# Adding a layer's constant row on Pool instead of DVE, in the node stage of a two-layer graph network

## The chip, the cores and the metric

The kernel runs on one core of one Trainium2 chip. The metric is the device time of one execution in microseconds. The engines are named as in the profile: PE (TensorE), DVE (VectorE), ACT (ScalarE), POOL (GpSimd) and SP (SyncE, which here only issues DMAs).

## The reference

Inputs are 50000 nodes with 256 features and 12500 edges. A first graph network (three layers) is added to x, and a second one, with quaternion-like linear maps, is applied to the result. Cut to what the change touches:

```python
h = jnp.maximum(_layernorm(x, axis=-1), 0.0)
x = x + _L0_gnn_ref(h, src, dst, thetas, phis, gammas, betas)
h = jnp.maximum(_layernorm(x, axis=-1), 0.0)
x = x + _L1_gnn_ref(h, edge_index, edge_type, ...)
# at the end of _L1_gnn_ref:
#   h_out = clifford_linear(h_hc + h_agg, upd_w, upd_b)
```

For a node without outgoing edges the first network yields one constant row, the same for all such nodes. The stage over all nodes therefore computes, for every row, xp = x + constant, its layer norm and relu h, and out = xp + h times the update matrix + the update's bias. Later stages replace and add to the rows that have edges.

## The kernel before

The program is a sequence of stages on one core: setup, counting and sorting of the edges, three layers with scans over the sorted edges, all_nodes (L1282), messages and add_messages. Between stages all engines meet at a barrier.

all_nodes works on chunks of 512 rows (4 rows of 256 f32 on each of 128 partitions, G = 4), 98 chunks in all (TURNS), one per turn. Each engine runs its own list of steps by the helper staged (L76): in step s it calls each of its functions for chunk s plus a fixed lead, in the order in which they are written, and an instruction that waits holds back all that is behind it on that engine. The leads are:

- SP (L1342): load(s+4), store_relations(s), store(s). load waits until the store of the chunk six before has landed (xs has six slots). store waits for results(s) of DVE.
- POOL (L1370): relations(s+2), keep_gate(s). relations casts 128 edge types (L1359), waits for that cast, and issues an indirect DMA that gathers 128 rows of the relation table (L1362). keep_gate copies one column (L1368). Six slots, written out by SP in store_relations (L1340). This work is for the stage after.
- DVE (L1496): scales(s+2), add_constant(s+3), statistics(s+3), results(s). add_constant (L1467, two instructions) writes x plus the constant row to the tile h_d, which has three slots; statistics are L1474 and L1478, scales L1485 and L1486, and results (L1493) adds the product in PSUM to the chunk in xs, in place.
- ACT (L1403): transposed(s+1), which copies the transposes from PSUM (L1396), normalise(s+2) (L1388, in place in h_d), root(s+3) (L1401).
- PE (L1437): turn_h(s+1), eight transposes (L1418), and products(s): two short matmuls that put down the constant row and bias (L1429), and eight products, recorded as sixteen (L1432).

The slot of h_d for chunk c is free once turn_h(c-3) is done. At the start DVE builds the constant row cb and its bf16 parts (L1445 to L1459) and signals cb_ready. The constant row is added to PSUM by the matmul with pick and terms, so that results needs only x itself.

Of the kernel before, what the change touches and what calls it, by code (L numbers as in the profile page):

```python
# [7 lines left out]
ALU = mybir.AluOpType  # L8
# [67 lines left out]
def staged(eng, total, slots, *steps, chain=None, counts=(), peel=0):  # L76

    ahead = max(a for a, _ in steps)  # L80

    def at(s):
        for a, step in steps:
            if 0 <= s + a < total:
                step(s + a, (s + a) % slots, (s + a) // slots)

    loops = (total - ahead - peel) // slots - 1
    for s in range(-ahead, slots):
        at(s)
    with eng.Fori(0, loops) as i:  # L90
        if chain:
            chain.loop(i, sum(counts) * slots)
        for u in range(slots, 2 * slots):
            for a, step in steps:
                step(i * slots + (u + a), (u + a) % slots, i + (u + a) // slots)
        if chain:
            chain.end(loops)
    for s in range((loops + 1) * slots, total):
        at(s)


def settle(eng, m):

    eng.sem_inc(m.settled, 1)  # L104
# [1177 lines left out]
def all_nodes(nc, m):  # L1282
# [5 lines left out]
    TURNS = -(-N // ROWS)  # L1288
    XS = 6
    xs = sb("xs", [P, XS, G, D], F32)  # L1290
    h = sb("h_d", [P, 3, G, D], F32)
# [3 lines left out]
    cb = used_up[:, 2 * G * D:2 * G * D + 2 * 2 * D].rearrange("p (w g k) -> p w g k", w=2, g=2)  # L1295
# [11 lines left out]
    c_ready, c_ps, cb_ready, mv_ready, std_ready, ln_ready, dve_own = (  # L1307
        sem(n) for n in ("c_ready", "c_ps", "cb_ready", "mv_ready", "std_ready", "ln_ready", "dve_own"))
    xp_ready, hT_ready, res_ready, h_ready, out_ps = (
        Signal(sem(n), 1) for n in ("xp_ready", "hT_ready", "res_ready", "h_ready", "out_ps"))  # L1310
    hT_ps = Signal(sem("hT_ps"), 2)
    loaded = [sem(f"loaded{q}") for q in range(XS)]
    stored = [sem(f"stored{q}") for q in range(XS)]
    SLOTS = XS
# [10 lines left out]
    with nc.Block() as block:  # L1325
        @block.sync
        def _(sp):
            def load(c, q, turn):
                sp.wait_ge(stored[q], turn * 16)
                sp.dma_start(xs[:, q, :, :], m.x[bass.ds(at(c), ROWS), :].rearrange("(p g) k -> p g k", g=G)).then_inc(loaded[q], 16)  # L1330

            def store(c, q, turn):
                if isinstance(c, int) and c == TURNS - 1:
                    sp.wait_ge(stored[(c - 1) % XS], ((c - 1) // XS + 1) * 16)
                sp.wait_ge(res_ready.sem, res_ready.done(c))
                sp.dma_start(m.out[bass.ds(at(c), ROWS), :].rearrange("(p g) k -> p g k", g=G), xs[:, q, :, :]).then_inc(stored[q], 16)

            def store_relations(t, q, turn):
                sp.wait_ge(rel_in[q], (turn + 1) * 16)
                sp.dma_start(m.relations[bass.ds(t * P, P), :], rel[q][:, 0:D]).then_inc(rel_out[q], 16)  # L1340

            staged(sp, TURNS, SLOTS, (4, load), (0, store_relations), (0, store), peel=1)  # L1342
            for t in range(TURNS, TILES):
                store_relations(t, t % SLOTS, t // SLOTS)
            for q in range(SLOTS):
                sp.wait_ge(rel_out[q], len(range(q, TILES, SLOTS)) * 16)
            for q in range(XS):
                sp.wait_ge(stored[q], len(range(q, TURNS, XS)) * 16)

        @block.gpsimd  # L1350
        def _(g):
            g.sem_inc(gate_kept.sem, gate_kept.ahead)

            def relations(t, q, turn):

                g.wait_ge(rel_out[q], turn * 16)
                g.wait_ge(gate_kept.sem, gate_kept.free(t, SLOTS))
                settle(g, m)
                g.tensor_copy(rel_of[:, q:q + 1], m.meta[:, bass.ds(t, 1), M_TYPE]).then_inc(rel_of_ready, 1)  # L1359
                g.wait_ge(rel_of_ready, t + 1)  # L1360
                settle(g, m)
                g.indirect_dma_start(out=rel[q][:, :], out_offset=None, in_=m.rel_table,  # L1362
                                     in_offset=bass.IndirectOffsetOnAxis(ap=rel_of[:, q:q + 1], axis=0)).then_inc(rel_in[q], 16)

            def keep_gate(t, q, turn):
                g.wait_ge(rel_in[q], (turn + 1) * 16)
                settle(g, m)
                g.tensor_copy(m.gates[:, bass.ds(t, 1)], rel[q][:, D:D + 1]).then_inc(gate_kept.sem, 1)  # L1368

            staged(g, TURNS, SLOTS, (2, relations), (0, keep_gate))  # L1370
            for t in range(TURNS, TILES):
                relations(t, t % SLOTS, t // SLOTS)
                keep_gate(t, t % SLOTS, t // SLOTS)
# [65 lines left out]
        @block.vector  # L1439
        def _(v):  # L1440
            chain = Chain(v, dve_own)
            v.sem_inc(xp_ready.sem, xp_ready.ahead)
            v.sem_inc(res_ready.sem, res_ready.ahead)
            v.wait_ge(c_ps, 1)
            v.memset(terms[:, :], 0.0)  # L1445
            v.memset(pick[:, :], 0.0).then_inc(zeroed, 1)
            for n in range(2):
                v.tensor_copy(cb[:, 0, n, :], ps[:, 4, 0:D])
            chain(v.tensor_tensor(cb[:, 1, 0, :], ps[:, 4, 0:D], m.updb[:, :], ALU.add))
            v.wait_ge(zeroed, 1)  # L1450
            chain(v.tensor_copy(parts[:, 0, :], cb[:, 1, 0, :]))
            chain(v.tensor_sub(rest[:, 0, :], cb[:, 1, 0, :], parts[:, 0, :]))
            chain(v.tensor_copy(parts[:, 1, :], rest[:, 0, :]))
            chain(v.tensor_sub(rest[:, 1, :], rest[:, 0, :], parts[:, 1, :]))
            chain(v.tensor_copy(parts[:, 2, :], rest[:, 1, :]))
            for k in range(3):
                v.memset(pick[32 * k:32 * k + 1, :], 1.0)
                last = v.tensor_copy(terms[32 * k:32 * k + 1, :], parts[32 * k:32 * k + 1, k, :])
            last.then_inc(cb_ready, 1)  # L1459
            v.wait_ge(cb_ready, 1)  # L1460

            def add_constant(c, q, turn):
                v.wait_ge(loaded[q], (turn + 1) * 16)
                v.wait_ge(hT_ps.sem, hT_ps.free(c, 3))
                xp = h[:, q % 3, :, :]
                for b in range(2):
                    last = v.tensor_tensor(xp[:, 2 * b:2 * b + 2, :], xs[:, q, 2 * b:2 * b + 2, :], cb[:, 0, :, :], ALU.add)  # L1467
                last.then_inc(xp_ready.sem, 1)

            def statistics(c, q, turn):  # L1470
                v.wait_ge(xp_ready.sem, xp_ready.done(c))
                xp, q = h[:, q % 3, :, :], q % 2
                for n in range(G):
                    last = v.bn_stats(stats[:, n, :], xp[:, n, :])  # L1474
                chain(last)
                settle(v, m)
                for n in range(G):
                    last = v.bn_aggr(mv[:, q, n, :], stats[:, n, :])  # L1478
                last.then_inc(mv_ready, 1)

            def scales(c, q, turn):
                q = q % 2
                v.wait_ge(h_ready.sem, h_ready.free(c, 2))
                v.wait_ge(std_ready, c + 1)
                chain(v.reciprocal(rstd[:, q, :], std[:, :]))  # L1485
                v.scalar_tensor_tensor(nmr[:, q, :], mv[:, q, :, 0], -1.0, rstd[:, q, :], ALU.mult, ALU.mult).then_inc(ln_ready, 1)  # L1486

            def results(c, q, turn):
                v.wait_ge(out_ps.sem, out_ps.done(c))
                v.wait_ge(xp_ready.sem, xp_ready.done(c))  # L1490
                for b in range(2):
                    half = xs[:, q, 2 * b:2 * b + 2, :]
                    last = v.tensor_tensor(half, ps[:, 4 + 2 * (q % 2) + b, :].rearrange("p (g k) -> p g k", g=2), half, ALU.add)  # L1493
                last.then_inc(res_ready.sem, 1)

            staged(v, TURNS, SLOTS, (2, scales), (3, add_constant), (3, statistics), (0, results), chain=chain, counts=(1, 0, 1, 0))  # L1496


def add_messages(nc, m):
# [144 lines left out]
```

## Time and profile before

| | us |
|---|---|
| median of 3 runs | 2558.85 |
| lowest and highest | 2554.04, 2568.37 |
| the profiled execution's own time | 2556.77 |
| its span | 2555.0 |
| PE busy over the span | 1925.8 (75%) |
| DVE busy | 1961.8 (77%) |
| ACT busy | 1142.0 (45%) |
| POOL busy | 1315.1 (51%) |

The profile is of one execution. Its shares are means over ten stages; the stage over all nodes lies between about 1405 and 1898 us, some 493 us or a fifth of the span. A time of an instruction is its duration in nanoseconds; a wait is the time an engine sat idle before an instruction, with what ended it. SPq rows are the times in which SP issued a DMA, and landing is counted from there.

### The profile page before, as it was taken

Reading aid. Unit: us, or ns where it says so; the run is one execution under the profiler, and the core shown is the slowest. Engines: PE = TensorE matmul, PEld = TensorE weight load, DVE = VectorE, ACT = ScalarE, POOL = GpSimd, SP = SyncE. Lnnn points to the kernel's source line nnn. Section 1 sums busy time; section 2 is a strip of 40 time slices with the busy share of each in tenths; the row PEclk is TensorE's granted clock in tenths of the full one; section 3 lists DMA queues with packets and bytes.
Section 4 is the critical chain, followed back from the end, with each engine's and each line's share of the span. In section 5 each row is a group of like instructions: output and inputs, shape, how many; then the busy total and the mean of one; then the engine's idle time right before and its main releaser. Section 6 shows DMA issues by size and latency. Waiting matters only on the chain. (4 is left out here: it accounts for less than half of the span.)

```text
span 2555.0 us, 47806 instructions
## 1 busy us (share of the span) xinstructions
PE 1925.8 (75%) x10616; PEld 1581.7 (62%) x10616; DVE 1961.8 (77%) x6240; ACT 1142.0 (45%) x2705; POOL 1315.1 (51%) x1723
## 2 busy tenths in 40 slices
PE   3758787885770978868787799999977777757673
PEld 2347676774450657756676688888856666646553
DVE  3967777774992978989698899999969999953441
ACT  0024444443550764456444567677645555521110
POOL 0046666673765337733576333333326777736665
PEclk8979999998555999989999899999989999988876
DMA  2024344344330334423343688888853444427664
GB/s 56 0 77 131 131 131 129 128 138 98 98 93 3 103 107 86 90 69 115 93 89 73 209 276 277 275 274 277 276 200 120 141 142 144 143 100 138 130 129 73
DMA packets 223435, 342.46 MB, mean 134 GB/s; under 512 B 45337, under 2 KB 169966, under 8 KB 223386
## 3 DMA queue, kind: packets, MB, share of 16 engines
q1 hardware_dynamic: 168986, 225.61, 28.3%
q0 software_dynamic: 54400, 116.32, 17.9%
q8 instruction: 16, 0.26, 0.0%
q14 instruction: 33, 0.27, 0.0%
HBM read 186.04 MB, written 158.05 MB: 135 GB/s over the span
## 5 line engine op out<-in xcount | busy, mean ns | idle before, releaser
L1432 PE MATMUL banks<-upd,wt 128*128 128x256 f32 x1568 | 356.1, 380 | 0.0
L1432 PEld LDWEIGHTS banks<-upd,wt 128*128 128x128 f32 x1568 | 299.2, 191 | 50.3 <-issue 0.3
L819 PE MATMUL banks<-big,wt 128*128 (+1 forms) x1600 | 239.7, 283 | 67.7 <-DMA rows<-projected,pidx 67.2
L935 DVE TENSOR_TENSOR_SCAN back_vals<-back_same,back_carry,back_vals 128x256 f32<-128x256 bf16 x300 | 268.7, 937 | 6.8 <-DVE back_carry L940 0.2
L819 PEld LDWEIGHTS banks<-big,wt 128*128 128x128 f32 x1600 | 212.8, 194 | 89.2 <-issue 61.7
L736 POOL DMA_INDIRECT rows<-projected,pidx x200 | 207.1, 1035 | 64.8 <-issue 53.2
L1586 PE MATMUL banks<-big 128*128 128x256 f32 x600 | 169.6, 452 | 71.9 <-DVE big L1609 71.9
L1552 POOL DMA_INDIRECT out<-big,idx_a x100 | 162.5, 1625 | 114.7 <-DMA out<-big,idx_a 52.1
L1041 PE MATMUL banks<-wt,xc_p 128*128 128x256 f32 x800 | 200.4, 395 | 20.7 <-ACT xc_p L1011 19.3
L1388 ACT ACTIVATE h_d<-h_d,nmr_d,rstd_d 128x256 f32<-128x256 f32 x392 | 202.5, 594 | 0.5 <-DVE nmr_d L1486 0.5
L1586 PEld LDWEIGHTS banks<-big 128*128 128x128 f32 x600 | 137.5, 232 | 103.9 <-issue 37.1
L672 PE MATMUL banks<-wt,hT 128*128 128x256 f32 x800 | 183.6, 382 | 0.0
L1041 PEld LDWEIGHTS banks<-wt,xc_p 128*128 128x128 f32 x800 | 147.4, 194 | 55.8 <-issue 39.1
L997 POOL COPY big<-xc_p 128x512 f32 (+1 forms) x100 | 75.6, 756 | 191.6 <-ACT xc_p L1011 191.6
L1359 POOL CAST rel_of<-meta 128x1 int32 (+1 forms) x100 | 41.4, 414 | 242.6 <-DMA relations<-rel 228.2
L672 PEld LDWEIGHTS banks<-wt,hT 128*128 128x128 f32 x800 | 148.2, 190 | 18.1
L780 ACT ACTIVATE junk_f<-masked 128x256 bf16<-128x256 f32 x300 | 121.2, 407 | 69.7 <-DVE masked L879 69.7
L775 ACT ACTIVATE turned<-banks 128x512 f32<-128x512 f32 x100 | 59.7, 597 | 183.0 <-PE banks L821 183.0
L1474 DVE BATCH_NORM_STATS2 stats_d<-h_d 128x6 f32<-128x256 f32 x392 | 137.7, 414 | 3.4
L864 DVE TENSOR_TENSOR_SCAN big<-same,big,summed 128x256 f32 (+1 forms) x200 | 139.0, 738 | 0.1
L1362 POOL DMA_INDIRECT rel<-rel_table,rel_of x100 | 96.9, 969 | 79.4 <-POOL rel_of L1359 79.4
L523 POOL DMA_INDIRECT sorted_edges<-row,place x100 | 99.1, 991 | 71.9 <-DVE row L591 41.9
(233 smaller groups left out, 4918.2 us busy)
## 6 DMA issues: line engine op xcount, KB each, us to landing
xs<-in_x SPq DMA_DIRECT2D x98, 512.0 KB, 4.1
out<-xs SPq DMA_DIRECT2D x98, 512.0 KB, 2.9
projected<-rows_p SPq DMA_DIRECT2D x100, 256.0 KB, 2.1
rows<-sorted_edges SPq DMA_DIRECT2D x50, 256.0 KB
relations<-rel SPq DMA_DIRECT2D x100, 128.0 KB, 3.9
ld<-sorted_edges SPq DMA_DIRECT2D x50, 256.0 KB
ld<-relations SPq DMA_DIRECT2D x50, 256.0 KB
messages<-res SPq DMA_DIRECT2D x50, 256.0 KB, 2.2
```

The costliest lines, as they stand in the source:

```text
L672: last = pe.matmul(ps[:, 2, u * D:u * D + D], hT[:, n, u * P:u * P + P], m.wt[:, 0, n // 2, n % 2, :], start=(n == 0), stop=(n == 3))
L736: g.indirect_dma_start(out=rows[:, 2 * q + u, :], out_offset=None, in_=m.projected, in_offset=bass.IndirectOffsetOnAxis(ap=pidx[:, q, u:u ...
L780: last = a.activation(junk[:, q % 2, h, :], masked[:, q % 2, h, :], ACT.Square, accum_out=m.sums[:, 1, h, bass.ds(c, 1)])
L819: pe.matmul(o[:, u * P:u * P + P], m.wt[:, l, 1, kh, h * P:h * P + P], m.feat[:, kh, bass.ds(c * CW + (1 + u * P), P)], start=(kh == 0), s ...
L864: last = v.tensor_tensor_scan(m.feat[:, h, bass.ds(c * CW + 1, CW)], same, values, m.feat[:, h, bass.ds(c * CW, 1)], ALU.mult, ALU.max)
L935: last = v.tensor_tensor_scan(f, self.same[:, q, ::-1], f, self.carry[:, 1 - q, h, :], ALU.mult, ALU.max)
L1041: last = pe.matmul(ps[:, q, u * D:u * D + D], xc[:, q, kh, u * P:u * P + P], m.wt[:, l, 0, kh, :], start=(kh == 0), stop=(kh == 1))
L1388: last = a.activation(row, row, ACT.Relu, bias=nmr[:, q, n:n + 1], scale=rstd[:, q, n:n + 1])
L1432: last = pe.matmul(ps[:, 4 + 2 * q + n // 2, (n % 2) * D:(n % 2) * D + D], hT[:, q, n, kh * P:kh * P + P], m.upd[:, kh, :], start=False, s ...
L1474: last = v.bn_stats(stats[:, n, :], xp[:, n, :])
L1552: g.indirect_dma_start(out=m.out, out_offset=bass.IndirectOffsetOnAxis(ap=idx[:, q, u:u + 1], axis=0), in_=sums[:, q, u, :], in_offset=Non ...
L1586: last = pe.matmul(ps[:, BANKS * q + u // 2, (u % 2) * D:(u % 2) * D + D], equal[:, q, w, u * P:u * P + P], rows[:, q, w, :], start=(w == ...
```

## The change

DVE's function add_constant becomes one of Pool. On Pool it is the first function in each step, with a lead of 4 in place of 3; Pool first waits for cb_ready. The signal xp_ready, which says that the sum is in h_d, is now given by Pool. DVE keeps the other three functions in their order and with their leads.

```diff
         @block.gpsimd
         def _(g):
             g.sem_inc(gate_kept.sem, gate_kept.ahead)
+            g.sem_inc(xp_ready.sem, xp_ready.ahead)
+            g.wait_ge(cb_ready, 1)
+
+            def add_constant(c, q, turn):
+                g.wait_ge(loaded[q], (turn + 1) * 16)
+                g.wait_ge(hT_ps.sem, hT_ps.free(c, 3))
+                xp = h[:, q % 3, :, :]
+                for b in range(2):
+                    last = g.tensor_tensor(xp[:, 2 * b:2 * b + 2, :], xs[:, q, 2 * b:2 * b + 2, :], cb[:, 0, :, :], ALU.add)
+                last.then_inc(xp_ready.sem, 1)
...
-            staged(g, TURNS, SLOTS, (2, relations), (0, keep_gate))
+            staged(g, TURNS, SLOTS, (4, add_constant), (2, relations), (0, keep_gate))
...
         @block.vector
         def _(v):
             chain = Chain(v, dve_own)
-            v.sem_inc(xp_ready.sem, xp_ready.ahead)
...
-            def add_constant(c, q, turn):
-                v.wait_ge(loaded[q], (turn + 1) * 16)
-                v.wait_ge(hT_ps.sem, hT_ps.free(c, 3))
-                xp = h[:, q % 3, :, :]
-                for b in range(2):
-                    last = v.tensor_tensor(xp[:, 2 * b:2 * b + 2, :], xs[:, q, 2 * b:2 * b + 2, :], cb[:, 0, :, :], ALU.add)
-                last.then_inc(xp_ready.sem, 1)
...
-            staged(v, TURNS, SLOTS, (2, scales), (3, add_constant), (3, statistics), (0, results), chain=chain, counts=(1, 0, 1, 0))
+            staged(v, TURNS, SLOTS, (2, scales), (3, statistics), (0, results), chain=chain, counts=(1, 1, 0))
```

## Rows read from the trace of the kernel before

**Rows 1.** One stretch of the stage: length, busy us (instructions), clock, DMA share, GB/s.
```profile
core 0: us, PE busy (x) PEld busy (x) DVE busy (x) ACT busy (x) POOL busy (x), PEclk, DMA share, GB/s
1750.00:1800.00 50.00, 50.00 (x277) 43.50 (x276) 47.43 (x150) 34.50 (x73) 16.45 (x32) 1.00 0.82 277
```

**Rows 2.** Timeline of the stage's tail: start, duration, instruction, [idle before <-releaser].
```profile
1888.61 1.29 DVE L1493 TENSOR_TENSOR xs<-banks,xs 128x512 f32<-128x512 f32 x2 [3.47 <-PE banks L1432]
...
1892.49 1.29 DVE L1493 TENSOR_TENSOR xs<-banks,xs 128x512 f32<-128x512 f32 x2 [2.60 <-PE banks L1432]
```

**Rows 3.** Timeline of one steady turn and the start of the next.
```profile
1645.73 1.04 PE L1418 MATMUL banks<-ident,h_d 128*128 128x128 f32 x8
...
1646.61 0.59 PE L1429 MATMUL banks<-terms_d,pick_d 128*128 128x512 bf16 x2
...
1647.39 0.33 SPq L1336 DMA_DIRECT2D out<-xs  x1
...
1647.78 2.07 ACT L1388 ACTIVATE h_d<-h_d,nmr_d,rstd_d 128x256 f32<-128x256 f32 x4
1647.93 0.35 SPq L1330 DMA_DIRECT2D xs<-in_x  x1
...
1648.75 1.41 DVE L1474 BATCH_NORM_STATS2 stats_d<-h_d 128x6 f32<-128x256 f32 x4
...
1650.49 1.04 PE L1418 MATMUL banks<-ident,h_d 128*128 128x128 f32 x8
...
1650.69 1.29 DVE L1493 TENSOR_TENSOR xs<-banks,xs 128x512 f32<-128x512 f32 x2
...
1652.01 0.33 SPq L1336 DMA_DIRECT2D out<-xs  x1
...
1652.18 1.29 DVE L1467 TENSOR_TENSOR h_d<-xs,wt 128x512 f32<-128x512 f32 x2
...
1653.51 1.41 DVE L1474 BATCH_NORM_STATS2 stats_d<-h_d 128x6 f32<-128x256 f32 x4
```

**Rows 4.** Timeline of the start: first store, the load behind it, the addition of its chunk.
```profile
1433.13 0.35 SPq L1336 DMA_DIRECT2D out<-xs  x1
...
1433.52 0.43 SPq L1330 DMA_DIRECT2D xs<-in_x  x1
...
1438.06 1.29 DVE L1467 TENSOR_TENSOR h_d<-xs,wt 128x512 f32<-128x512 f32 x2
```

**Rows 5.** SP's loads by line; landings: the first load's, those from 1600 to 1700.
```profile
L1330 SPq DMA_DIRECT2D xs<-in_x x98: 351/355/1182, 1405.9 to 1871.3; - x98
DMA to landing us min/median/max: 3.3/3.3/3.3
DMA to landing us min/median/max: 3.9/4.1/4.5
```

**Rows 6.** Waits from 1500 to 1800 us: total, times, longest.
```profile
POOL rel_of L1359 <- DMA relations<-rel: 150.8, 64, 3.0
DVE h_d L1467 <- DMA xs<-in_x: 0.4, 2, 0.2
```

**Rows 7.** The moved instruction, by line: ns min/median/max, first and last start.
```profile
L1467 DVE TENSOR_TENSOR h_d<-xs,wt x196: 679/690/705, 1412.5 to 1876.5; 128x512 f32<-128x512 f32 x196
```

**Rows 8.** Pool's instructions by line, its wait for the cast, DVE's small instruction of messages.
```profile
L1125 POOL TENSOR_TENSOR hg<-hg,ld x50: 1263/1496/1562, 1909.0 to 2255.8; 128x512 f32<-128x512 f32 x50
L1131 POOL TENSOR_TENSOR xb<-wt,updb x100: 721/736/1184, 1904.1 to 2255.1; 128x256 f32<-128x256 f32 x100
L1359 POOL CAST rel_of<-meta x100: 174/366/744, 1406.1 to 1877.4; 128x1 int32 x90, 128x1 int32<-128x1 f32 x10
POOL rel L1362 <- POOL rel_of L1359: 50.0, 63, 0.8
L1362 POOL DMA_INDIRECT rel<-rel_table,rel_of x100: 960/966/1212, 1407.1 to 1878.3; - x100
L1264 DVE SCALAR_TENSOR_TENSOR nmr_m<-mv_m,rstd_m x50: 160/554/595, 1907.3 to 2253.4; 128x2 f32<-128x2 f32 x50
```

## The prediction

> **What bounds the kernel now.** I read the page first, only to see where the changed stage lies: between about 1405 and 1898 us of a 2555.0 us span. Then I read the stretches of 50 us each; of the eight from 1450 to 1850 us, alike but for a few tenths, one stands in [rows 1]: TensorE is busy 50.00 of 50 us at a granted clock of 1.00 (its level of 2.4 GHz), DVE 47.4, ScalarE 34.5, Pool 16.5, and the 16 DMA engines 0.82 of the time at 275 GB/s. So two engines are candidates, and the shares don't say which of them sets the pace, nor whether something else stands directly behind.
>
> The tail answers the first question. When no transposes are left, one turn's products follow the last ones after 3.88 us (DVE's result additions start at 1888.61 and 1892.49, and before them DVE sits idle for 3.47 and 2.60 us) [rows 2]. Within the stage the transposes of L1418 start at 1645.73 and the first product of the same turn starts 0.88 us later, at 1646.61 [rows 3]. 3.88 + 0.88 = 4.76 us, and the turns come every 4.76 us (transposes at 1645.73 and 1650.49) [rows 3]. TensorE's own work is thus the whole turn, whether DVE is full or idle. **TensorE is the bound; taking work from DVE cannot make the turn shorter.**
>
> The second question is what is nearly late. A ring runs through SP and DVE, and the order of the queues fixes it. SP's step s issues load(s+4), the store of the relations, and store(s), which waits for results(s). So load(s+5) goes out right behind store(s). DVE's step s+2 holds scales(s+4), add(s+5), statistics(s+5) and only then results(s+2), which releases store(s+2) and, right behind it, load(s+7). The ring therefore takes two turns, 9.52 us. The first turns show that the pairing is this one: after five loads at the start the sixth is issued at 1433.52, behind the first store at 1433.13, and DVE's addition of chunk 5 starts at 1438.06 [rows 4]. In the steady stretch: load issued at 1647.93, addition at 1652.18, that is 4.25 us later [rows 3], while the landing takes 3.9 to 4.5 us, median 4.1 [rows 5]. DVE waits for a load in two turns only, 0.4 us in all [rows 6], but the data comes hardly a tenth of a us before it is taken. The ring's parts, from [rows 3]: landing 4.1; addition to start of statistics 1.33 (1652.18 to 1653.51); statistics and aggregation up to the results' start 1.94 (1648.75 to 1650.69); results up to the store's issue 1.32 (1650.69 to 1652.01); store to next load 0.54 (1647.39 to 1647.93). Sum 9.23 us, or 4.62 a turn: **0.3 us of slack in two turns.**
>
> **The change part by part.** Removed from DVE: two additions of 128x512 f32 a turn, 690 ns each [rows 7], 1.29 us for the pair. DVE has no wait that this removes, and TensorE doesn't wait for DVE: worth 0 in the steady turns. The cover is TensorE's 4.76 us of work.
>
> Added to Pool: the same pair. The only Pool instruction of this kernel with this shape and two SBUF inputs is L1125: 1263 ns at least, 1496 median, 1562 at most; L1131 at half the width takes 736, and pairs of it run back to back [rows 8]. L1125's median comes from a stage where DVE runs scans beside it, which this stage hasn't got. I take the lower figure, 2 x 1.26 = 2.52 us, and keep 2 x 1.50 = 3.00 for the upper bound. Below 1.26 there is no row.
>
> The new ring: the addition is now first in Pool's step, chunk s+5 in step s+1, and waits for that load's landing. "Four turns ahead" doesn't help, since load(s+5) goes out no earlier than before. DVE's statistics(s+5) still come in its step s+2 ahead of results(s+2), and now wait for Pool. Queued behind that wait on DVE are the aggregation, results(s+2) and scales(s+5); behind results(s+2) stand SP's store and the next load. The other wait of the addition, for transposes of chunk c-3, is over when turn s+2's transposes are: they ended about 5 us before the landing [rows 3], so it costs nothing. New sum: 4.1 landing + 0.05 hand-over + 2.52 + 0.06 hand-over to DVE + 1.94 + 1.32 + 0.54 = 10.53 us in two turns, **5.27 us a turn instead of 4.76, +0.505 us**. (The hand-overs are estimates, from the 0.03 to 0.15 us between an end and a dependent start in [rows 3].) The slack of 0.3 us per ring is used up first; the addition costs 1.2 us more.
>
> How many turns: the ring is closed from load 5 (1433.52, [rows 4]) to load 97, the last, at 1871.3 [rows 5]: 92 turns, 437.8 us, 4.76 each. 92 x 0.505 = 46.5 us. After the last load the tail is unchanged: TensorE's remaining turns (21.2 us up to the last results at 1892.49 [rows 2]).
>
> Bounds of the ring: a load issued with nothing ahead of it lands in 3.3 us [rows 5]; then 9.73, 4.87 a turn, +10 us. With a landing of 4.5 [rows 5] and 3.00 us of additions it is 11.41, 5.71 a turn, +87 us; each end alone gives 5.47 or 5.51 (+65, +69). I stay at 4.1, since a store of 512 KB still goes out 0.54 us ahead of every load and its data is moved first.
>
> The start: DVE's first addition begins at 1412.5 [rows 7], and the first statistics wait for it. On Pool it takes 1.23 us longer: +1.2 us. Afterwards DVE isn't held by additions 1 to 3 (1.33 us each), which could give back up to 4.0 us; but scales and normalisation of chunk 0 stay late and TensorE's first transposes hang on them, so I count +1.2 and keep -2.8 as the other end.
>
> Moved past on Pool: its casts, gathers and gate copies now stand behind the addition, and wait for cb_ready at the start. Per turn: cast 0.19 (an estimate from its least 174 ns) + 0.80 idle for its own result (50.0 us in 63 waits) + gather issue 0.96 + gate copy, of one column like the cast, 0.19 = 2.14 us [rows 8], plus 2.52: 4.66 us and gaps. Before, Pool waited 2.4 us a turn for relation stores (150.8 us in 64 waits) [rows 6]; that cover goes. It fits into 5.27 us. The relations of chunk s+3 go out in the same Pool step, two turns ahead of SP's store of them; if a gather takes as long as a load to land, 4.1 us [rows 5], it is late by nothing.
>
> DVE's nmr (L1486) reads two SBUF operands while Pool adds. In the stage of messages the like instruction L1264 takes 554 ns median against 160 at least. Pool's cast, beside DVE's additions now, shows the reverse: 366 median, 744 at most, 174 at least [rows 8]. The Trainium skill, SBUF — State Buffer, Who interferes with whom, says that a DVE instruction with two SBUF inputs and a GpSimd instruction that reads SBUF block each other for a whole instruction; by that rule the trace agrees, and one addition of Pool could hold nmr. Price by rows: nmr 1.26 us later. Its ring is reciprocal and nmr 0.36 (an estimate, twice the 160 ns and a gap), block 1.26, normalisation 2.07, transposes 0.88, products 3.88, results 1.29 and 0.2 for hand-overs: 9.94 in two turns, 4.97 a turn, under 5.27: 0 us in the sum.
>
> Sum against the profiled execution's own 2556.77 us (span 2555.0, 1.77 around it; it lies 0.1% below the median 2558.85): + 46.5 + 1.2 = **2604.5 us, I say 2604**, +1.9%.
>
> **The rivals.** (B) *The ring opens and Pool or TensorE is the bound.* If the load lands at 3.3 to 3.5 us once the DMA engines are less full, the ring is 4.87 to 4.97, and Pool's 4.66 + 0.15 for three hand-overs is 4.81. For it: 0.82 DMA share leaves traffic that might thin out. Against: the store ahead of the load is there in every turn, and landings of the steady stretch spread by 0.4 us only. At 4.81: 92 x 0.05 + 1.2 = +6; about 2563; at 4.87, 2568.
>
> (C) *The port blocks twice.* If nmr is held by both additions of a turn, the second ring is 9.94 + 1.26 = 11.2, 5.60 a turn: 92 x 0.84 + 1.2 = +78, 2635. Against: L1264's 554 ns is less than one L1131; it gets in between two of them. A dearer addition (3.00) has nearly the same effect, 2627.
>
> (D) *Faster: DVE's line is the bound.* DVE goes in order without waits, 47.4 of 50 us [rows 1]; were TensorE only stretched by it, each turn would give back something. It decides if TensorE's passes can be closer than 4.76, for over 0.5% by 0.14 us, 4.62. The tail's 3.88 + 0.88 with DVE idle speaks against it. What remains is the start, -2.8: 2554, which is no change by measurement.
>
> **How the numbers follow.** Ring as forecast (with its single bounds, 2568 to 2627) 0.74; B 0.16; C 0.06; D 0.04. A measurement of this kernel tells about 0.5% (13 us) from no change. Faster: 0.02, half of D. Same: the other half of D, and nearly all of B, 0.16 together. Slower: forecast, C and the rest of B, 0.82. The range reaches from 2566, within B, to 2630, above the dearer addition and short of C.
>
> **What the changed profile would show.** Right: a turn of 5.2 to 5.3 us; TensorE busy about 45 of 50 us, with waits; Pool's L1125-like addition at 1.26 us, released by the load; DVE's statistics waiting over 1 us a turn for Pool; DVE near 33 of 50; load landing still 4.1. B: landing below 3.6, or Pool without a wait and a turn at 4.8 to 4.9. C: L1486 above 1 us, and ScalarE's normalisation waiting for it with TensorE behind. D: a turn of 4.7 us or less. Wrong altogether would be a load whose landing no longer follows its store, or a Pool addition far off 1.26 us.

## The result and the profile after

The changed kernel takes 2620.74 us (median of 4 runs, 2614.2 to 2629.7), the one before 2559.61 us (4 runs). The ratio is 1.0238, with a 95% interval of 1.0193 to 1.0283: **slower by 2.4%**, 61 us. The interval excludes no change; whether the loss is above 2% it leaves open. Forecast were 2604 us, +1.9%. The profiled execution took 2629.7 us (span 2627.7), the longest of the four.

First the stretches that answer to [rows 1] (busy us and instructions of each engine, granted clock, DMA share, GB/s):

```profile
1600.00:1650.00 50.00, 46.40 (x244) 38.01 (x243) 34.77 (x112) 32.00 (x67) 35.41 (x48) 1.00 0.75 243
1750.00:1800.00 50.00, 46.43 (x249) 38.36 (x248) 33.80 (x117) 32.03 (x68) 36.02 (x49) 1.00 0.76 245
```

DVE fell from 47.4 to 33.8 us and Pool rose from 16.5 to 36.0. No engine is full now: TensorE has 46.4 of 50 us at the same clock. Something that is no single engine sets the turn. Next the loads, stores and additions by line (ns min/median/max, first and last start), with the landing of the loads from 1600 to 1700 us, which answer to [rows 5, 7]:

```profile
L1330 SPq DMA_DIRECT2D xs<-in_x x98: 351/355/565, 1414.2 to 1934.4; - x98
L1336 SPq DMA_DIRECT2D out<-xs x98: 332/332/349, 1443.5 to 1957.3; - x98
L1361 POOL TENSOR_TENSOR h_d<-xs,wt x196: 1254/1271/1289, 1420.8 to 1940.2; 128x512 f32<-128x512 f32 x196
DMA to landing us min/median/max: 4.1/4.2/4.3
```

I take a kernel's turn from its stores: (last start - first start) / 97. After it is (1957.3 - 1443.5) / 97 = **5.30 us**; before, the first store starts at 1433.13 [rows 4] and the last at 1893.86 in the timeline, 4.75. Now one turn, to be laid beside [rows 3]:

```profile
1642.17 0.35 SPq L1330 DMA_DIRECT2D xs<-in_x  x1
...
1646.47 2.50 POOL L1361 TENSOR_TENSOR h_d<-xs,wt 128x512 f32<-128x512 f32 x2 [0.69 <-DMA xs<-in_x]
...
1647.01 0.33 SPq L1336 DMA_DIRECT2D out<-xs  x1
...
1647.55 0.35 SPq L1330 DMA_DIRECT2D xs<-in_x  x1
...
1649.00 1.40 DVE L1475 BATCH_NORM_STATS2 stats_d<-h_d 128x6 f32<-128x256 f32 x4 [1.24 <-POOL h_d L1361]
...
1650.86 1.26 DVE L1494 TENSOR_TENSOR xs<-banks,xs 128x512 f32<-128x512 f32 x2
...
1651.89 2.50 POOL L1361 TENSOR_TENSOR h_d<-xs,wt 128x512 f32<-128x512 f32 x2 [0.82 <-DMA xs<-in_x]
...
1652.29 0.33 SPq L1336 DMA_DIRECT2D out<-xs  x1
1652.83 0.35 SPq L1330 DMA_DIRECT2D xs<-in_x  x1
```

This is the ring, a closed chain in which each step waits for the one before, and the last releases the next load. Load at 1642.17, Pool's addition 4.30 us later and at once on the landing; statistics at 1649.00, 2.53 later; results at 1650.86, 1.86 later; store at 1652.29, 1.43 later; the next load but one at 1652.83, 0.54 later. The sum is 10.66 us in two turns, 5.33 a turn. From load 5, behind the first store (1443.92), to load 97 (1934.4) it is 490.5 us for 92 turns, the same 5.33.

The waits from 1500 to 1800 us (total, times, longest), beside [rows 6]:

```profile
DVE stats_d L1475 <- POOL h_d L1361: 81.4, 53, 2.8
...
POOL h_d L1361 <- DMA xs<-in_x: 40.1, 45, 2.0
ACT h_d L1398 <- DVE nmr_d L1487: 31.9, 49, 1.3
...
PE banks L1428 <- ACT h_d L1398: 21.6, 32, 2.3
...
DVE xs L1494 <- PE banks L1442: 1.7, 2, 0.9
```

DVE waits for Pool, Pool for the load. Beside it, new, ScalarE waits for nmr and TensorE for ScalarE: L1487 takes 612 ns at the median and 1325 at most, where Pool's addition is running. But the last row says how far that reaches: results wait for the products in 2 of 56 turns only, 1.7 us in all, so a late normalisation hardly ever holds the store. The tail is new too (timeline from the last gather on):

```profile
1956.88 0.96 POOL L1372 DMA_INDIRECT rel<-rel_table,rel_of  x1 [0.79 <-POOL rel_of L1369]
1957.35 0.33 SPq L1336 DMA_DIRECT2D out<-xs  x1
1957.72 4.13 SPq L1340 DMA_DIRECT2D relations<-rel  x2
1961.66 0.18 POOL L1378 COPY gates<-rel 128x1 f32<-128x1 f32 x1 [3.82 <-DMA rel<-rel_table,rel_of]
...
1971.18 0.06 DVE L922 MEMSET back_carry<- 128x2 f32 x1 [13.91 <-PEq L185]
```

The same place in the kernel before, from Pool's last instruction of the stage to the next stage's first on DVE:

```profile
1882.14 0.18 POOL L1368 COPY gates<-rel 128x1 f32<-128x1 f32 x1 [2.85 <-DMA rel<-rel_table,rel_of]
...
1893.86 0.33 SPq L1336 DMA_DIRECT2D out<-xs  x1
...
1898.66 0.06 DVE L922 MEMSET back_carry<- 128x2 f32 x1 [4.88 <-PEq L185]
```

Pool has lost the lead that it had built with the gathers. The last gather starts at 1956.88, before it was at 1878.3 [rows 8], 15 us ahead of the last store; the last relation store now comes at 1961.5, and the next stage's first DVE instruction at 1971.2, 13.8 us after the last store's issue in place of 4.8.

**Where the time went**, from first load to the next stage: 557.0 us (1414.2 to 1971.2) against 492.8 (1405.9 to 1898.7), +64.2. Of it 52.7 lie between loads 5 and 97, 2.1 between the first load and the first store, 0.4 between last load and last store, 9.0 behind the last store. The stages ahead differ by 8.3 us between these two executions, though nothing in them changed; those behind by 0.2.

### The profile page after: what moved, and what is told of

The parts are those of the page before. It is cut to its first block and busy times, and to the rows that moved or that the text cites. A ratio compares the mean times of both kernels' runs of the same rounds, so it can differ in the third digit from the quotient of the medians.

```text
span 2627.7 us, 47700 instructions
## 1 busy us (share of the span) xinstructions
PE 1946.8 (74%) x10616; PEld 1581.9 (60%) x10616; DVE 1877.1 (71%) x6044; ACT 1143.3 (44%) x2705; POOL 1530.4 (58%) x1919
## 5 line engine op out<-in xcount | busy, mean ns | idle before, releaser
L1361 POOL TENSOR_TENSOR h_d<-xs,wt 128x512 f32<-128x512 f32 x196 | 244.8, 1270 | 97.7 <-DMA xs<-in_x 72.9
L736 POOL DMA_INDIRECT rows<-projected,pidx x200 | 207.3, 1036 | 65.3 <-issue 52.7
L1428 PE MATMUL banks<-ident,h_d 128*128 128x128 f32 x784 | 107.3, 281 | 52.4 <-ACT h_d L1398 38.3
```

Of the source, the lines that this page charges most:

```text
L736: g.indirect_dma_start(out=rows[:, 2 * q + u, :], out_offset=None, in_=m.projected, in_offset=bass.IndirectOffsetOnAxis(ap=pidx[:, q, u:u ...
L1361: last = g.tensor_tensor(xp[:, 2 * b:2 * b + 2, :], xs[:, q, 2 * b:2 * b + 2, :], cb[:, 0, :, :], ALU.add)
```

## The experiments

Three theories of what makes the turn longer. **1, the load ring**: as above. **2, Pool's occupancy**: two additions, cast, gather issue and copy fill the turn. **3, the port**: nmr is held by Pool's additions, so normalisation and transposes are late. "Ratio" is against the kernel before, run on the same chip. Where Pool adds, it also holds the longer tail, 4 to 10 us or up to 0.4%, so the turn is the sharper measure of the ring.

### Cast ahead of the additions

```diff
-            staged(g, TURNS, SLOTS, (4, add_constant), (2, relations), (0, keep_gate))
+            staged(g, TURNS, SLOTS, (2, cast), (4, add_constant), (2, relations), (0, keep_gate))
```

> The changed kernel with Pool's cast of the edge types put ahead of the addition in each step, so that the 0.80 us that Pool sat idle for its own cast is covered by the addition: Pool's work falls from 4.6 to 3.8 us a turn. Theory 1 (load ring): Pool's addition starts at the landing as before, the turn stays at 5.2 to 5.35 us, time 2605 to 2622 (a little below 2620, since 22 of 98 additions did not wait for a load). Theory 2 (Pool's occupancy): the turn falls to 4.8, time 2567. Theory 3 (nmr held): unchanged, 5.3.

Ratio 1.0222 (1.0194 to 1.0251), turn (1933.5 - 1424.0) / 97 = 5.25 us. Pool's 0.80 us of idling for its cast is gone from its waits, and the turn is shorter by 0.05. Theory 2 falls as the main cause.

### The load one chunk earlier, in the changed kernel and in the one before

```diff
-            staged(sp, TURNS, SLOTS, (4, load), (0, store_relations), (0, store), peel=1)
+            staged(sp, TURNS, SLOTS, (5, load), (0, store_relations), (0, store), peel=1)
```

> The changed kernel with SP's load one chunk further ahead: load(s+5) is issued in SP's step s, before store(s), and waits only for the landing of store(s-1). Theory 1 (the ring load, landing, Pool's addition, statistics, results, store, next load sets the turn of 5.33 us): the load now goes out some 2.4 us earlier, the ring opens, the turn falls to 4.76 to 4.85 us and the time to 2556 to 2570 us, against 2620. Theory 2 (Pool's own work of 4.6 us a turn and its gaps is the bound): Pool does the same, the turn stays near 5.3 and the time near 2615. Theory 3 (nmr is held by Pool's additions, so normalisation and transposes are late): nothing of that changes, the turn stays near 5.3.

> The kernel before with the same earlier load as e1. Theory 1: the ring there has 0.3 us of slack in two turns and TensorE sets the 4.76 us, so no change, 2555 to 2563. If loads did limit it, it would be faster by up to 5 us. It also shows whether the earlier load costs anything by itself.

Both miss. The changed kernel goes to 1.0405 (1.0375 to 1.0436), turn 5.71; the kernel before to 1.0505 (1.0466 to 1.0544), turn 6.09. The timeline of SP's queue, changed kernel with the earlier load:

```profile
1644.01 0.35 SPq L1330 DMA_DIRECT2D xs<-in_x  x1
1644.57 0.33 SPq L1340 DMA_DIRECT2D relations<-rel  x1
1645.16 0.33 SPq L1336 DMA_DIRECT2D out<-xs  x1
1649.76 0.35 SPq L1330 DMA_DIRECT2D xs<-in_x  x1
1650.31 0.33 SPq L1340 DMA_DIRECT2D relations<-rel  x1
1650.84 0.33 SPq L1336 DMA_DIRECT2D out<-xs  x1
```

With six slots the load of s+5 waits for the landing of store(s-1), and store(s) stands behind it on SP. The store now goes out 1.15 us behind a load and 0.59 us behind the 128 KB of the relations, and lands after 4.4 to 4.8 us, where in the changed kernel, 4 to 5 us behind the load ahead of it, it took 2.9. So SP has a ring of one turn: landing 4.60 (1645.16 to 1649.76), then 1.08 to the next store, 5.68 us. In the kernel before with the earlier load the store lands after 4.9 us at the median, and the same ring gives 6.0. I had reckoned with a landing of 2.9 and so with a wait that is over before the store is due. These runs say nothing between the theories; they show that another ring stands a few tenths of a us away.

### Results ahead of the statistics

```diff
-            staged(v, TURNS, SLOTS, (2, scales), (3, statistics), (0, results), chain=chain, counts=(1, 1, 0))
+            staged(v, TURNS, SLOTS, (2, scales), (0, results), (3, statistics), chain=chain, counts=(1, 0, 1))
```

> The changed kernel with DVE's results(s) ahead of statistics(s+3) in each step, so that the store no longer stands behind the wait for Pool. Theory 1 (load ring): the ring now spans three turns (10.7 us, 3.6 a turn) and opens; the turn falls to 4.76 to 4.9, time 2556 to 2575. Theory 2 (Pool's occupancy): stays at 5.3, 2615. Theory 3 (nmr held): statistics come later in the step and scales right after, so the turn stays at 5.3 or grows.

Ratio 1.0404 (1.0375 to 1.0433), turn 5.73: a miss of theory 1's forecast. The waits from 1500 to 1800 us name what took over:

```profile
ACT std_d L1411 <- DVE mv_d L1479: 130.5, 52, 3.1
DVE xs L1494 <- PE banks L1442: 95.5, 52, 2.6
```

DVE now waits for the products before it takes the statistics, and the normalisation of chunk s+3, its transposes and products(s+2) follow from them: in its timeline results start at 1644.92, statistics at 1646.12, the normalisation at 1649.25, the transposes at 1651.37; the results that wait for their products start at 1656.38, 11.46 us after the results from which the chain started, over two turns: 5.73 a turn, as measured. This ring exists only in this order. The run is inconclusive for the load ring.

### Half of the load's bytes

```diff
+                rows = G if isinstance(c, int) and c < XS else G // 2
-                sp.dma_start(xs[:, q, :, :], m.x[...][...]...
+                sp.dma_start(xs[:, q, 0:rows, :], m.x[...][:, 0:rows, :]...
```

> The changed kernel; from chunk 6 on SP loads only two of a chunk's four rows, so half of the load's bytes (the other two rows are left as they were in the slot). Everything else is the same. Theory 1 (load ring): the load lands some 0.8 us earlier, the ring falls from 10.68 to 9.9 us, the turn from 5.33 to 4.95, the time by 35 us against the changed kernel, to a ratio of 1.009 against before. Theory 3 (normalisation late through nmr) and any bound within the engines: no change, ratio 1.02.

This kernel leaves out two of the four rows of each load from chunk 6 on, so its result is wrong; its work on the engines is the same. Ratio 1.0123 (1.0087 to 1.0159), turn (1913.5 - 1432.5) / 97 = 4.96 us; 4.95 was forecast. The landings from 1600 to 1700 us:

```profile
DMA to landing us min/median/max: 3.3/3.3/3.6
```

No engine's work changed, only the landing of the loads, by 0.9 us, and the turn fell by 0.34. (The relation stores land sooner too, 3.1 us at the median for 3.9, but in neither kernel does Pool or DVE wait for them from 1500 to 1800 us.) That is theory 1 and not 2 or 3. In two turns 0.68 of the 0.9 us came back; some of Pool's additions then no longer wait for a load (from 1646.36 to 1651.11, 4.75 us, Pool runs through), so the second limit is reached.

### A signal after each of Pool's additions, without and with the early cast

```diff
-                last.then_inc(xp_ready.sem, 1)
+                    last.then_inc(first_ready if b == 0 else xp_ready.sem, 1)
...
+                    if n == 0:
+                        v.wait_ge(first_ready, c + 1)
+                    if n == 2:
+                        v.wait_ge(xp_ready.sem, xp_ready.done(c))
```

> The changed kernel with a signal of its own after the first of Pool's two additions, so that DVE's first two statistics start while Pool does the second: 0.70 us less between landing and the end of the statistics. Theory 1 (load ring): the ring falls from 10.68 to 9.98, the turn from 5.33 to 4.99, the time by 31 us against the changed kernel, ratio 1.010 against before. Theory 3 (nmr held): Pool adds as long as before, nmr is held as before, ratio stays at 1.02.

> e11 and e4 together: the changed kernel with a signal after each of Pool's two additions, and the cast ahead of them. e11's turn was 5.08 us where its ring gives 4.99, and Pool's work of 4.75 us a turn was near. Theory 1 (load ring, with Pool's occupancy as a second limit close behind): 4.99 to 5.0 a turn, ratio 1.012. If the rest over the ring has another cause, 5.08 and 1.017 as in e11.

Ratio 1.0169 (1.0127 to 1.0211) and turn 5.08 without the cast moved, 1.0127 (1.0088 to 1.0166) and 4.97 with it. The first missed its forecast (4.99, ratio 1.010) by 0.09 us a turn; the second met its own. The ring's 4.99 is met once Pool's 0.80 us is out of the way. The same cast gave 0.05 us where the ring stood at 5.3: Pool's occupancy is the limit just behind the ring.

### nmr without two SBUF tensors

```diff
-                v.scalar_tensor_tensor(nmr[:, q, :], mv[:, q, :, 0], -1.0, rstd[:, q, :], ALU.mult, ALU.mult).then_inc(ln_ready, 1)
+                for n in range(G):
+                    last = v.tensor_scalar(nmr[:, q, n:n + 1], mv[:, q, n, 0:1], rstd[:, q, n:n + 1], -1.0, ALU.mult, ALU.mult)
+                last.then_inc(ln_ready, 1)
```

> The changed kernel with nmr made by four tensor_scalar instructions, one SBUF tensor input each with the reciprocal as its per-partition scalar, in place of one instruction with two SBUF inputs. If these aren't held by Pool's additions, normalisation starts 0.5 us earlier on the mean. Theory 1 (load ring): the turn stays at 5.3, ratio 1.02. Theory 3 (nmr held, normalisation and transposes late): the turn falls to 5.0, ratio 1.01. If the four are held too, they take over 0.6 us together and nothing is told apart.

Ratio 1.0232 (1.0189 to 1.0275), turn (1956.8 - 1442.1) / 97 = 5.31 us, as the changed kernel.

```profile
L1488 DVE TENSOR_SCALAR nmr_d<-mv_d,rstd_d x392: 201/205/216, 1424.9 to 1944.1; 128x1 f32<-128x1 f32 x196
```

None of the 392 is held (201 to 216 ns, also beside Pool's additions). Together four take 0.58 us, about the mean of the one instruction that is replaced (33.9 us for 56, 0.61), so the mean start of normalisation hardly moved; what went are the holds of up to 1.3 us. They were worth nothing: against theory 3, though a run with nmr at 0.16 us throughout would say more. The waits of the changed kernel say it too: nmr stands ahead of statistics that wait for Pool in 53 of 56 turns, and results hardly ever wait for the products.

### Half of the additions on each engine

```diff
-                for b in range(2):
...
+                g.tensor_tensor(xp[:, 0:2, :], xs[:, q, 0:2, :], cb[:, 0, :, :], ALU.add).then_inc(xp_ready.sem, 1)
...
+            def add_half(c, q, turn):
+                v.wait_ge(loaded[q], (turn + 1) * 16)
+                v.wait_ge(hT_ps.sem, hT_ps.free(c, 3))
+                v.tensor_tensor(h[:, q % 3, 2:4, :], xs[:, q, 2:4, :], cb[:, 0, :, :], ALU.add).then_inc(half_ready, 1)
...
+            staged(v, TURNS, SLOTS, (2, scales), (3, add_half), (3, statistics), (0, results), chain=chain, counts=(1, 0, 1, 0))
```

The second kernel is the first with DVE's statistics of its own two rows ahead of the wait for Pool's.

> Half of the change: Pool adds the constant to rows 0 and 1 of a chunk, DVE to rows 2 and 3 (its place in DVE's order is that of before); the statistics wait for both. The time of the addition between landing and statistics should be 1.25 us (Pool's one) if both run beside each other, as before. Theory 1 (load ring) without a collision: ring 9.4 us, 4.7 a turn, so TensorE's 4.76 holds: ratio 1.000 against before. If Pool's and DVE's additions, both with two SBUF inputs, hold each other: 1.9 us, ring 10.0, turn 5.0, ratio 1.010. Theory that any addition on Pool costs through nmr or the normalisation: half of the loss, 1.012.

> e8 with DVE's statistics of its own two rows ahead of the wait for Pool's. Landing to end of statistics is then 2.7 us without a collision and with DVE first at the port, as in the kernel before: turn 4.76, ratio 1.000. If DVE's addition is held by Pool's, 3.3 us: ring 9.9, turn 4.9 to 5.0, ratio 1.006 to 1.010.

Ratios 1.0155 (1.0114 to 1.0195) and 1.0104 (1.0051 to 1.0158), turns (1915.2 - 1427.5) / 97 = 5.03 and (1911.6 - 1436.7) / 97 = 4.90 us. Without a collision 4.76 was expected for both; with one 5.0 and a ratio of 1.010 for the first, whose ratio came out above that, and 4.9 to 5.0 for the second. Two places of the first one's timeline show the collision both ways round:

```profile
1639.41 0.69 DVE L1473 TENSOR_TENSOR h_d<-xs,wt 128x512 f32<-128x512 f32 x1
1639.41 1.82 POOL L1361 TENSOR_TENSOR h_d<-xs,wt 128x512 f32<-128x512 f32 x1 [1.41 <-DMA xs<-in_x]
...
1639.93 0.35 SPq L1331 DMA_DIRECT2D xs<-in_x  x1
...
1644.35 1.27 POOL L1361 TENSOR_TENSOR h_d<-xs,wt 128x512 f32<-128x512 f32 x1 [1.01 <-DMA xs<-in_x]
1644.50 1.13 DVE L1492 SCALAR_TENSOR_TENSOR nmr_d<-mv_d,rstd_d 128x4 f32<-128x4 f32 x1
...
1645.56 0.68 DVE L1473 TENSOR_TENSOR h_d<-xs,wt 128x512 f32<-128x512 f32 x1
...
1650.19 0.35 SPq L1331 DMA_DIRECT2D xs<-in_x  x1
```

At 1639.41 both start and Pool needs 1.82 us, 0.57 more than its least. At 1644.35 Pool is first: nmr is held to 1645.63, Pool's end, and DVE's addition, behind it in order, starts only then. So landing to sum is 1.8 to 1.9 us in either case, as the colliding branch had it. The turn alone doesn't decide: 5.03 us is also what half of the whole change's loss would give. But from 1500 to 1800 us DVE never waits for products in this kernel, and the load ring closes in the piece above (loads at 1639.93 and 1650.19, 10.26 us in two turns). This is where the port has a price: DVE's next instruction is on the ring. In the changed kernel DVE waits for Pool's sum behind nmr anyway, and the hold is hidden.

### The addition three chunks ahead

```diff
-            staged(g, TURNS, SLOTS, (4, add_constant), (2, relations), (0, keep_gate))
+            staged(g, TURNS, SLOTS, (3, add_constant), (2, relations), (0, keep_gate))
```

> The changed kernel with Pool's addition three chunks ahead, not four. Theory 1 (load ring): the addition starts at the landing either way, so the turn stays at 5.3 us and the ratio at 1.02. Rival (the lead of four is what costs or saves something, through the order against casts and gathers): a turn that differs by over 0.1 us, ratio away from 1.02 by 0.4% or more.

Ratio 1.0244 (1.0207 to 1.0282), turn (1948.3 - 1428.5) / 97 = 5.36 us. The lead of four is worth at most 0.06 us a turn. The load's issue decides when an addition starts, and that did not move.

### The kernel before with a later load

```diff
-            staged(sp, TURNS, SLOTS, (4, load), (0, store_relations), (0, store), peel=1)
+            staged(sp, TURNS, SLOTS, (0, store_relations), (4, load), (0, store), peel=1)
```

> The kernel before (additions on DVE), with SP's store of the relations ahead of the load in each step: the load goes out 0.55 us later and behind 128 KB more. Theory 1 (the load ring has 0.3 us of slack in two turns): the ring grows from 9.23 to about 10.2 us, the turn from 4.76 to 4.9 to 5.1, the time by 13 to 32 us. Rival (TensorE alone sets the turn there, no ring near it): no change within 0.5%.

Ratio 1.0167 (1.0128 to 1.0206), turn (1933.1 - 1435.2) / 97 = 5.13 us. The additions are DVE's, TensorE's work is unchanged, and the time grows by 39 us by the medians, in the direction forecast but more than its 13 to 32 us, as the turn is just above its 4.9 to 5.1. Its waits from 1500 to 1800 us, the landings of its loads from 1600 to 1700 us, and a piece of its timeline:

```profile
DVE h_d L1467 <- DMA xs<-in_x: 27.2, 44, 1.4
```

```profile
DMA to landing us min/median/max: 4.3/4.8/4.9
```

```profile
1648.35 0.35 SPq L1330 DMA_DIRECT2D xs<-in_x  x1
...
1652.94 1.37 DVE L1467 TENSOR_TENSOR h_d<-xs,wt 128x512 f32<-128x512 f32 x2 [0.80 <-DMA xs<-in_x]
...
1657.63 0.33 SPq L1336 DMA_DIRECT2D out<-xs  x1
...
1658.70 0.58 SPq L1330 DMA_DIRECT2D xs<-in_x  x1
```

The load follows its store after 1.07 us in place of 0.54 and lands after 4.8 at the median in place of 4.1, since 128 KB lie between them; DVE, which had waited for a load twice in 300 us, waits 44 times. The ring from load to the next but one is 10.35 us, 5.17 a turn. So the kernel before was as close to its ring as its trace said.

## Why the prediction was right, and where its steps were off

**TensorE as the bound before, nothing to gain from DVE.** Held: DVE lost 13.6 of 47.4 us and nothing became faster.

**The ring of two turns.** Held. It was read from the order of SP's and DVE's steps and closes in the trace after; its length followed what was put in: 0.9 us less landing (4.96 us), 0.70 less between landing and the end of the statistics (4.97, with Pool's cast out of the way), 0.5 us more between store and load and 0.7 more landing in the kernel before (5.13).

**Size of the ring.** 5.27 forecast, 5.33 between loads 5 and 97. The addition was right: 1271 ns median for 1.26, as L1125's least time said. The term that was mis-sized is load to addition: 4.30 measured for 4.1 + 0.05. Statistics to results was 1.86 for 1.94, results to store 1.43 for 1.32. 92 turns make of the difference 6 us (52.7 for 46.5).

**"After the last load the tail is unchanged."** This step failed, by 9.4 us, the largest miss. Pool waited for relation stores before, so I read its wait as cover that goes and as nothing more. It was also a lead of several chunks. Now its last gathers start at 1951.5 and 1956.9, each waited for by its copy, and Pool's last copy starts at 1961.66, 4.31 us behind the last store; before it started 11.7 us ahead of it. The next stage starts 9.52 us behind that copy, and 4.31 + 9.52 = 13.83 us in place of 4.80 are the 9 us. This distance is nearly the same in every run whose last copy comes late: 9.51 to 9.53 us in the nine kernels in which Pool does the whole addition, 9.75 in the two in which it does half, and 9.51 in the kernel before with the earlier load (copy at 2014.14, next stage at 2023.65). Where the last copy comes 16 us ahead of the next stage, in the kernel before and in its variant with the later load, the next stage starts 4.80 us behind the last store. So the stage ends some 9.5 us behind Pool's last instruction or 4.8 us behind the last store, whichever is later. No row shows what Pool does in the 9.5 us, and no run changed the tail alone. In all, the runs in which Pool adds have 8 to 15 us between the last store and the next stage, the two variants of the kernel before 4.8 and 4.9.

**The start.** +1.2 forecast, +2.1 measured. The transposes of chunk 0 do hang on the later sum; nmr of chunk 0 was held as well (1.00 us).

**The port.** Forecast as 0 in the sum, and so it was, though nmr was held oftener than not and ScalarE and TensorE show waits behind it. The trace agrees with the rule cited from the Trainium skill (SBUF — State Buffer, Who interferes with whom), that the two block each other for a whole instruction: in the half-and-half run nmr was held to the end of Pool's addition, and Pool's addition grew by 0.57 us beside DVE's of 0.69. The reverse shows in Pool's cast as well: with DVE's additions gone its median fell from 366 ns to 183.

**The rivals.** B: the landing did not shrink with the DMA share (4.2 us at 0.76), so the ring did not open; but its second limit was real, at 4.75 us where 4.81 was reckoned. C: nmr took up to 1.33 us, about one addition, never two. D: no turn was below 4.75.

The sum of the forecast was 47.7 us, that of the stage 64.2, that of the medians 61. That the time still fell inside the range is in part luck: the room above the forecast was there for a dearer addition, which did not come (1.27 us), and the unforeseen tail used it.

## What to carry to other kernels

Before moving work off a full engine, follow the data, not the engine: if the moved step lies between a load's landing and the store behind which a later load is queued, its longer duration on the new engine is paid in full once the ring's slack is gone, however idle that engine is. An earlier place in the order doesn't help while the load itself goes out no earlier. And an engine that waits a lot may be ahead of the others; taking its lead shows at the end of the stage, where the next stage here starts some 9.5 us behind that engine's last instruction.

## What was not expected of the hardware

- A store of 512 KB lands after 2.9 us at the median where the load ahead of it was issued 4 to 5 us before, and after 4.4 to 5.2 us with a load issued 1.0 to 1.3 us and 128 KB of relations 0.4 to 0.6 us ahead on the same queue. A wait for it then holds all that is behind.
- 128 KB between a store and a load lengthened the load's landing by 0.7 us (4.1 to 4.8 at the median).
- The next stage starts 9.51 to 9.75 us behind Pool's last copy in all twelve kernels in which that copy comes late, though no instruction of Pool is recorded in between.
- tensor_scalar with a per-partition scalar from SBUF was not held by Pool's additions once in 392 times; scalar_tensor_tensor with two SBUF tensors of 128x4 was held for up to 1.2 us (1325 ns for 161).
- Whether loads on a queue other than SP's would open the ring was not tried.
